# Expert rows added by DMA, routing weights folded into the hidden rows, and slot lists by scatter

### Which function is being tuned?

```python
# attention: 8 heads of 64; each token is mixed with the one before it
xq = (xn + xx * x_q) @ Wq.T          # xk, xv likewise; xx = previous token - xn
qb = 2 * schmitt_bits(xq) - 1        # a scan in time; kb likewise
sim = qb @ kb.T                      # causal
xo = softmax(sim) @ sigmoid(xv)
attn = emb1 * xo + emb0 * (1 - xo)
# mixture: 64 experts, 4 per token, F = 128, and two shared experts
topk_idx = top_k(logits + router_bias, 4)
w = scores[topk_idx] / (sum + 1e-8)  # combine[token, expert]
h = silu(xn @ Wg[e]) * (xn @ Wu[e])  # for every expert e
out = sum over e of (h * combine[:, e]) @ Wd[e]  + shared experts
```

### What does the change do?

The routing weight goes with the slot: a table in HBM, cleared first, gets for each pair the token's number and its weight by 64 indirect scatters that GpSimd issues (8 bytes for each of 128 rows); the table is read back and gives the rows to gather and, as a per-row factor, the weight in the product of the gate and up halves. The one-hot products are gone, and VectorE's routing arithmetic stands ahead of the second half of chunk 1. In attention GpSimd issues 64 indirect gathers that add the rows of `y_dram` onto `acc` in SBUF, those of the same tile one after the other, all at the start of the stage; its weighing and adding and VectorE's additions of the sums are gone. The head's result is added to `acc` once per two heads, after the rows of that chunk have landed.

```diff
+            sp.wait_ge(table_clear, 1)
+            sp.dma_start(table_dram.rearrange("(p s) r -> p (s r)", p=P), table[:, :, :].rearrange("p s r -> p (s r)")).then_inc(table_zero, 16)
...
+            sp.wait_ge(table_out, 16 * K * NT)
+            sp.dma_start(table[:, :, :].rearrange("p s r -> p (s r)"), table_dram.rearrange("(p s) r -> p (s r)", p=P)).then_inc(table_in, 16)
...
+            def enter_pairs(group):
+
+                pool.wait_ge(table_zero, 16)
+                pool.wait_ge(pair_ok, 1)
+                for j in range(group * NT, (group + 1) * NT):
+                    pool.indirect_dma_start(out=table_dram, out_offset=bass.IndirectOffsetOnAxis(ap=row_of[:, j // NT, j % NT:j % NT + 1], axis=0),
+                                            in_=pair[:, j // NT, j % NT, :], in_offset=None).then_inc(table_out, 16)
...
+                if c >= 2:
+                    enter_pairs(2 * c - 4)
                 input_low(3 * c + 2)
+                if c >= 2:
+                    enter_pairs(2 * c - 3)
...
-                own.step(pool.tensor_copy(idx_now[:, r:r + 1], idx[:, bass.ds(s, 1)]))
+                own.step(pool.tensor_copy(idx_now[:, r:r + 1], table[:, bass.ds(s, 1), 0:1].rearrange("p a r -> p (a r)")))
...
-            pool.wait_ge(part_out, 16 * NT)
-            pool.wait_ge(sh_ps, SLOTS)
-
-            pool.nop(nofuse=True).then_inc(combined, 1)
-            def experts_sums(m, more):
-                for q in range(TPC):
-                    if q == 1:
-                        scale_values(m, 1)
-                    if q == 3 and more:
-                        scale_values(m + 1, 0)
-
-                    tile = m * -TPC + (NT - TPC + q)
-                    own.step(pool.tensor_copy(idx_now[:, 0:K], sloti[:, bass.ds(tile, 1), :].rearrange("p t k -> p (t k)")))
-                    pool.wait_ge(combined, m * TPC + (q + 1))
-                    pool.nop(nofuse=True)
-                    for k in range(K):
+
+            def rows_of(n):
+
+                pool.wait_ge(acc_in[chunks[n]], 16)
+                for k in range(K):
+                    for q in range(TPC):
+                        t = chunks[n] * TPC + q
+                        at_least(pool, rows_in_tile[q], 16 * (n * K + k))
                         pool.indirect_dma_start(
-                            out=yrows[:, k, :], out_offset=None, in_=y_dram,
-                            in_offset=bass.IndirectOffsetOnAxis(ap=idx_now[:, k:k + 1], axis=0)).then_inc(yrows_in, 16)
-                    pool.wait_ge(yrows_in, m * (16 * K * TPC) + 16 * K * (q + 1))
-                    pool.wait_ge(rows_added, m * TPC + (q + 1))
-                    w = wgt[:, :, bass.ds(tile, 1)].to_broadcast([P, K, D])
-                    own.step(pool.tensor_tensor(yrows[:, :, :], yrows[:, :, :], w, ALU.mult))
-                    own.step(pool.tensor_tensor(yrows[:, 0:2, :], yrows[:, 0:2, :], yrows[:, 2:4, :], ALU.add))
-                    pool.tensor_tensor(ysum[:, q % 2], yrows[:, 0, :], yrows[:, 1, :], ALU.add).then_inc(combined, 1)
-
-            with own.loop(H // 2 - 1, TPC * 3) as m:
-                experts_sums(m, True)
-            experts_sums(H // 2 - 1, False)
+                            out=acc[:, t, :], out_offset=None, in_=y_dram,
+                            in_offset=bass.IndirectOffsetOnAxis(ap=sloti[:, t, k:k + 1], axis=0),
+                            compute_op=ALU.add).then_inc(rows_in_tile[q], 16)
+                    if n and k == 0:
+                        pool.nop(nofuse=True).then_inc(rows_ok, 1)
+
+            for n in range(NCH):
+                if n == NCH - 1:
+                    scale_values(1, 0)
+                rows_of(n)
+            for q in range(TPC):
+                pool.wait_ge(rows_in_tile[q], 16 * K * NCH)
+            pool.nop(nofuse=True).then_inc(rows_ok, 1)
+            scale_values(1, 1)
+            for m in range(2, H // 2):
+                scale_values(m, 0)
+                scale_values(m, 1)
...
-            for m in range(2):
-                trigger(m, 1)
-                shift_mix(m, 2)
+            trigger(0, 1)
+            shift_mix(0, 2)
...
-            def pair(n):
-
-                t, k = n // K, n % K
-                at_least(dve, list_ps, n - 7)
-                dve.tensor_scalar(list_a[:, n % 8, :], iota_s[:, :], lof[:, k, t:t + 1], None, ALU.is_equal)
-                dve.tensor_scalar(list_b[:, n % 8, :], iota_s[:, :], hif[:, k, t:t + 1], tok_i[:, t:t + 1],
-                                  ALU.is_equal, ALU.mult).then_inc(pair_ok, 1)
-
-            trigger(0, 2)
-            shift_mix(0, 3)
+            own.step(dve.tensor_tensor(pair[:, :, :, :].bitcast(F32)[:, :, :, 1], wgt[:, :, :],
+                                       wsum[:, :].unsqueeze(1).to_broadcast([P, K, NT]), ALU.mult))
...
-            trigger(1, 2)
-            shift_mix(1, 3)
...
+            dve.scalar_tensor_tensor(row_of[:, :, :], lof[:, :, :], float(SLOTS), hif[:, :, :], ALU.mult, ALU.add).then_inc(pair_ok, 1)
+
+            trigger(1, 1)
+            shift_mix(1, 2)
+            for m in range(2):
+                trigger(m, 2)
+                shift_mix(m, 3)
 
             dve.wait_ge(eid_ps, 1)
             dve.tensor_copy(eid_row[:, :], psum[0:1, 6, 0:P]).then_inc(eidrow_ok, 1)
-
-            def pairs_of(m, n):
-                for j in list_share(m, n):
-                    pair(j)
-
-            pairs_of(0, 0)
             for m in range(2):
-                trigger(m, 3, lambda n: pairs_of((m * DC + n + 1) // DC, (n + 1) % DC))
-            for n in range(1, DC):
-                pairs_of(2, n)
-            dve.wait_ge(list_ps, K * NT)
-            dve.tensor_copy(idx[:, :], psum[:, 4, 0:P]).then_inc(idx_ok, 1)
...
-                dve.tensor_tensor(hb[:, kind], psum[:, 1 + kind, F:2 * F], sg[:, kind], ALU.mult).then_inc(h_ok[kind], 1)
+                if kind == 0:
+                    share = table[:, :, :].bitcast(F32)[:, bass.ds(s, 1), 1:2].rearrange("p a r -> p (a r)")
+                    dve.scalar_tensor_tensor(hb[:, kind], psum[:, 1 + kind, F:2 * F], share, sg[:, kind], ALU.mult, ALU.mult).then_inc(h_ok[kind], 1)
+                else:
+                    dve.tensor_tensor(hb[:, kind], psum[:, 1 + kind, F:2 * F], sg[:, kind], ALU.mult).then_inc(h_ok[kind], 1)
...
-            def add_rows(m, q):
-
-                tile = m * -TPC + (NT - TPC + q)
-                dve.wait_ge(combined, m * TPC + (q + 2))
-                dst = acc[:, bass.ds(tile, 1), :].rearrange("p a d -> p (a d)")
-                dve.tensor_tensor(dst, dst, ysum[:, q % 2], ALU.add).then_inc(rows_added, 1)
...
-                dve.tensor_tensor(xo[:, :, :], o[:, :, 0:DH], rden[:, :].unsqueeze(2).to_broadcast([P, TPC, DH]), ALU.mult).then_inc(o_read, 1)
+                dve.tensor_tensor(xo[:, c, :, hh * DH:(hh + 1) * DH], o[:, :, 0:DH], rden[:, :].unsqueeze(2).to_broadcast([P, TPC, DH]),
+                                  ALU.mult).then_inc(o_read, 1)
                 dve.wait_ge(o_read, m * NU + (v + 1 + SUMS_FREE))
-                dst = acc[:, c * TPC:(c + 1) * TPC, bass.ds(m * (2 * DH) + hh * DH, DH)]
-                dve.tensor_tensor(dst, dst, xo[:, :, :], ALU.add).then_inc(unit_ok, 1)
-                dve.wait_ge(unit_ok, m * NU + (v + 1))
+                if hh:
+                    n = chunks.index(c)
+                    dve.wait_ge(rows_ok, n + 1)
+                    dst = acc[:, c * TPC:(c + 1) * TPC, bass.ds(m * (2 * DH), 2 * DH)]
+                    dve.tensor_tensor(dst, dst, xo[:, c], ALU.add).then_inc(unit_ok, 1)
+                    dve.wait_ge(unit_ok, m * NCH + (n + 1))
```

More of the change, by code:

```diff
@@ L41 @@
 SLOTS = NT * NS
-SCORES_FREE, PROBS_FREE, SUMS_FREE, ROWS_FREE = 2, 4, 2, 2
-LIST_SHARE = [[5] * DC, [5] * DC, [8, 8, 8, 0]]
-assert sum(map(sum, LIST_SHARE)) == K * NT
+SCORES_FREE, PROBS_FREE, SUMS_FREE = 2, 4, 2
 WCOLS = DC * 2 * F + D
@@ L90, in loop @@
         self.base, self.n = outer + trips * per_trip, 0
[L93 to L97, removed]
 def slot_steps(step, loop):
@@ L126, in build @@
         v_dram = nc.dram_tensor("v_dram", [H, P, NT, VW], F32, kind="Internal").ap()
+        table_dram = nc.dram_tensor("table_dram", [P * SLOTS, 2], U32, kind="Internal").ap()
         y_slots = y_dram.rearrange("(s p) d -> s p d", p=P)
@@ L134, in build @@
         iota_e = sb("iota_e", [P, E])
-        iota_s = sb("iota_s", [P, P], F16)
         tok_i = sb("tok_i", [P, NT])
@@ L166, in build @@
         lof = sb("lof", [P, K, NT])
-        idx = sb("idx", [P, SLOTS], U32)
-        idx_now = sb("idx_now", [P, 2 * K], U32)
+        pair = sb("pair", [P, K, NT, 2], U32)
+        row_of = sb("row_of", [P, K, NT], U32)
+        table = sb("table", [P, SLOTS, 2], U32)
+        idx_now = sb("idx_now", [P, 4], U32)
         psum = ctx.enter_context(nc.psum_tensor("psum", [P, 8, CH], F32))
@@ L172, in build @@
             reg_b = sb("reg_b", [P, NT * D], phase=front)
-            reg_c = sb("reg_c", [P, 4608], phase=front)
```

(120 more changed lines are left out.)

### Where does the old version spend its time?

One profiled execution on the slowest core, in us unless ns is written; L12 is line 12 of the kernel. 1 busy time (PEld: TensorE's weight loads), 2 busy tenths in 40 slices (PEclk: granted clock), 3 DMA queues, 4 the chain that ended last, 5 costly groups with the idle time before them and its releaser, 6 DMA issues.

```text
span 1370.2 us, 23500 instructions
## 1 busy us (share of the span) xinstructions
PE 1194.4 (87%) x7014; PEld 910.3 (66%) x7014; DVE 1093.4 (80%) x1705; ACT 818.1 (60%) x1479; POOL 571.1 (42%) x441
## 2 busy tenths in 40 slices
PE   5868762888999999999999999999888898988988
PEld 5656541567889888889888888888534444444444
DVE  7999999877777767777767676666669989999887
ACT  4233220147667666677666666666667667777776
POOL 4854614132323222222223222332277676666672
PEclk9878886899999999999999999999889999999999
DMA  9500101339888888888878877877723222213231
GB/s 351 149 31 32 62 0 62 146 111 352 268 275 276 257 278 281 265 277 267 270 261 280 279 257 249 268 269 264 232 83 94 62 61 61 81 42 86 67 121 64
DMA packets 91303, 246.33 MB, mean 180 GB/s; under 512 B 11648, under 2 KB 30208, under 8 KB 90880
## 3 DMA queue, kind: packets, MB, share of 16 engines
q1 hardware_dynamic: 75904, 195.50, 39.6%
q0 software_dynamic: 15360, 50.34, 15.1%
HBM read 187.02 MB, written 58.79 MB: 179 GB/s over the span
## 4 chain that ended last, share of the span: by engine, by line
PE 32%; DMA 19%; issue 12%; DVE 10%; ACT 5%; SPq 2%; DVEq 0%; ACTq 0%; POOL 0%; POOLq 0%
PE psum L846 25%; DMA eraw<-wexperts 17%; DVE pl L1333 5%; PE psum L1002 3%; ACT ew_r L693 2%; PE psum L919 2%; ACT ysb L726 1%; SPq L366 1%; DMA acc<-part_dram 1%; DVE ph L1332 1%; SPq L433 1%; ACT ph L798 1%; PE psum L932 1%; PE psum L1005 1%; DVE acc L1307 1%
## 5 line engine op out<-in xcount | busy, mean ns | idle before, releaser
L1230 DVE TENSOR_TENSOR ew_r<-eraw,ew_r 128x1024 fp32r<-128x1024 f32 (+1 forms) x256 | 244.7, 956 | 175.0 <-ACT ew_r L693 174.3
L693 ACT ACTIVATE ew_r<-eraw 128x1024 fp32r<-128x1024 f32 (+1 forms) x256 | 217.1, 848 | 109.8 <-DMA eraw<-wexperts 90.4
L1333 DVE TENSOR_TENSOR pl<-pf,ph 128x1024 fp32r<-128x1024 f32 (+1 forms) x160 | 251.4, 1601 | 33.8 <-ACT ph L798 29.0
L846 PE MATMUL psum<-ph,v_r 128*65 128x512 f32 (+3 forms) x640 | 218.0, 390 | 41.1 <-DVE pl L1333 40.6
L553 POOL COPY idx_now<-idx 128x1 uint32 (+1 forms) x128 | 58.5, 457 | 391.9 <-PE psum L919 363.1
L846 PE MATMUL psum<-ew_r,xT_r 128*128 128x256 f32 x1536 | 217.5, 292 | 1.4 <-DVE xT_r L1240 1.4
L796 ACT ACTIVATE pf<-psum 128x1024 f32<-128x1024 f32 (+1 forms) x160 | 150.6, 944 | 109.2 <-PE psum L1005 54.0
L846 PE MATMUL psum<-sw_r,xst_r 128*128 128x256 f32 x1536 | 215.1, 290 | 0.5
L846 PEld LDWEIGHTS psum<-ew_r,xT_r 128*128 128x128 f32 x1536 | 193.8, 193 | 13.5 <-DVE xT_r L1240 1.8
L846 PEld LDWEIGHTS psum<-sw_r,xst_r 128*128 128x128 f32 x1536 | 192.0, 191 | 2.0 <-DVE sw_r L1235 1.9
L555 POOL DMA_INDIRECT xg<-xn_dram,idx_now x128 | 137.7, 1076 | 99.3 <-POOL idx_now L553 94.6
(11 more groups left out here) (165 smaller groups left out, 1994.3 us busy)
## 6 DMA issues: line engine op xcount, KB each, us to landing
eraw<-wexperts SPq DMA_DIRECT2D x128, 768.0 KB, 6.2
y_dram<-ysb SPq DMA_DIRECT2D x128, 256.0 KB, 3.2
sraw<-wshared SPq DMA_DIRECT2D x8, 768.0 KB, 8.4
v_dram<-vals SPq DMA_DIRECT2D x4, 1040.0 KB, 6.7
vraw<-v_dram SPq DMA_DIRECT2D x8, 520.0 KB, 4.9
reg_b<-x SPq DMA_DIRECT2D x4, 1024.0 KB, 9.7
xn_dram<-reg_b SPq DMA_DIRECT2D x4, 1024.0 KB, 8.3
xT_dram<-xnT SPq DMA_DIRECT2D x16, 256.0 KB, 3.7
```

The lines of the kernel that those rows point to most:

```text
L693: act.activation(ew_r[f % 2][:, 0, cols], eraw[:, f % 4, cols], ACT.Copy).then_inc(done, 1)
L846: mm = pe.matmul(dst, lhs[a], rhs[b], start=first and n == 0, stop=last and n == 2)
L1230: dve.tensor_tensor(ew_r[f % 2][:, 1, cols], eraw[:, f % 4, cols], as_f32(ew_r[f % 2][:, 0, cols]), ALU.subtract).then_inc(done, 1)
L1333: dve.tensor_tensor(pl[:, n % 4, :, o:CH], pf[:, n % 4, :, o:CH], as_f32(ph[:, n % 4, :, o:CH]), ALU.subtract).then_inc(p_low, 1)
```

### How long did it take before?

| what | value |
|---|---|
| time, median of 3 runs | 1385.02 us (1381.79 to 1385.85) |
| span of the profiled execution | 1370.2 us |
| TensorE busy | 1194.4 us (87%) |
| VectorE busy | 1093.4 us (80%) |
| ScalarE busy | 818.1 us (60%) |
| GpSimd busy | 571.1 us (42%) |

### Did it help?

Run time went up by 0.87%.

The changed kernel takes 1394.94 us (median of 9 runs, 1391.0 to 1396.81), the kernel before 1381.79 us beside it (9 runs, 1378.1 to 1391.94). The ratio is 1.0087, with a 95% interval of 1.006 to 1.0115: slower by about 0.9%. The profiled span after is 1388.9 us.

A forecast was written before the change was run, and what follows sets the result against it. VectorE, held up by GpSimd, was taken to bound attention before the change, ScalarE with TensorE after it. Sum: 1385 - 85 (attention) + 30 (front) + 15 (stall) = 1345 us, 8 times in 10 between 1300 and 1400.

The forecast's parts named there:

- The front 30 us later: Front, slot lists: 64 scatters at 1.21 us issue, 77 us, bring the table back near 320 us; about 30 us more.
- VectorE freed from GpSimd's arithmetic: Attention: without GpSimd's weighing and sums, VectorE's subtraction falls from 249 to about 177 us; VectorE has some 100 us less.
- Attention 85 us shorter at 1.85 us for a pair of score tiles, paced by ScalarE and TensorE: Attention: 160 pairs at 1.85 us, about 300 us in place of 385, so 85 us less.
- A stall of 15 us in the first pass, behind the issue of 64 adding gathers: Attention's first pass, some 85 us, wants all 64 gathers, which need at least 77 us of issue: about 15 us lost.
- The rival that would have made the kernel slower, adding transfers that stall the first pass: Attention: adding transfers over 2.5 us each instead of 1.2 stall the first pass some 95 us; about 1425 us; slower 0.23.

### Why was the prediction wrong?

The kernel was forecast to be faster, at 1345 us, with a chance of 0.72 for faster and 0.23 for slower. It is slower, 1394.94 us against 1381.79, by a ratio of 1.0087. The main cause is the time that GpSimd needs to issue the indirect transfers one after another, in both places that the change touches. In the front its 64 scatters put the first expert gather from 291.2 to 323.5 us, a loss of 32 us. In attention its 64 adding gathers need 132 us, the first pass waits about 47 us for them or for what is queued behind them, and of the about 61 us that the lighter VectorE gains only 14 us are left. Between 1075 and 1160 us the issue of these gathers is 71% of the chain that ended last, and their landing 7%.

- **The front 30 us later: right.** The gather stands 32 us later. With the front changed alone the kernel took 1411.63 us, a ratio of 1.0228. With half of the scatters left out it took 1370.82 us, and the gather was back at 292.0 us. The forecast had the first pairs entered near 205 us, 77 us of issue and some 25 us of subtractions in between, and the table back near 320 us; the trace has 206 us, 86 us (1.05 us for a scatter on average, and 0.30 us to the next) and 26 us, and GpSimd reads the table at 321.5 us. The last 32 scatters stand behind 17 us of work for the last projection, which GpSimd takes up at 254 us.
- **VectorE freed from GpSimd's arithmetic: right in mechanism and size.** Its subtraction for the low parts fell from 249.0 us (158 recorded) to 180.9 us (160), 177 forecast. The Trainium skill, "SBUF — State Buffer", section "SBUF: two separate sides", says that VectorE operations with two inputs in SBUF and GpSimd operations that read SBUF lock each other out of a shared port for a whole instruction. The trace agrees: the subtraction takes 1.23 us alone, 2.65 us while GpSimd weighs and adds before the change, and 1.23 us again beside the issue of gathers after it.
- **Attention 85 us shorter at 1.85 us for a pair of score tiles, paced by ScalarE and TensorE: too much by about 24 us.** With VectorE not waiting for the rows at all, attention took 342 us with an 11.5 us wait for GpSimd's scaling left in it, so about 331 us without waits, 61 us less than the 392.4 before. TensorE set the pace: it was busy for all 80 us of a window at full clock, at 1.98 us per pair, and ScalarE for 69. The 1.85 us came from ScalarE's share; 160 pairs at 0.13 us more are 21 of the 24 us.
- **A stall of 15 us in the first pass, behind the issue of 64 adding gathers: this is the step that failed.** The trace shows 37.3 us of waiting for the values of the second pass and 9.5 us for the last rows, 47 us in all. The forecast set at least 77 us of issue, at a plain gather's 1.21 us, against a first pass of 85 us; by these figures nothing would wait, so the 15 us was not worked out from them. Measured, an adding gather took 1.69 us to issue on average, 1.54 us at best, with 0.30 us to the next, so that 64 took 132 us. The first stood 10 us after attention's start, when the accumulator's load had landed, and the last had landed 146 us after that start. The first pass, longer than forecast too, needed the last rows 99 us after attention's start (at 1110 us in the trace, its wait of 37 us taken off), which leaves the 47. With the same gathers but no addition the kernel took 1361.8 us, 33 us less. With VectorE adding the head's result to a tile of its own, and so not waiting for the rows, it took 1356.36 us, 40 us less than the 1396.58 us of the same order of work with the wait.
- **Not foreseen: which instruction would wait.** The values of the second pass are scaled by GpSimd behind 48 gathers, and this wait of 37 us comes first. It isn't a cause by itself: with this scaling moved ahead of the later gathers the kernel took 1396.58 us, with 41 us of waits for the rows in place of it.
- **The rival that would have made the kernel slower, adding transfers that stall the first pass: right in kind.** It was priced for transfers of over 2.5 us, with a 95 us stall and 1425 us. At 132/64 = 2.06 us each they stalled it by 47 us, and that and the front were enough, since the gain was smaller than forecast.

The sum with the measured terms: -61 + 47 + 32 = +18 us, the 18.7 us between the two profiled spans; the medians differ by 13 us. Neither wrong term turns the sign alone: the forecast's sum with the stall at 47 us is 1377 us, with the gain at 61 us 1369 us. With attention changed alone the kernel took 1364.41 us, a ratio of 0.985, with the wait still in it.

What stays open is why the issue of an adding gather is longer, and whether the DMA engines would have brought the rows in time if it were not. VectorE's work is not the reason: from 1085 to 1113 us, with VectorE idle, each took 1.54 us all the same. GpSimd waited only 2.8 us for earlier gathers to land, but the DMA engines were busy at a share of 0.92 meanwhile.

### What carries over to other kernels?

Work that is taken off an engine and put into indirect DMAs is not free: count each as a slot in the queue of the engine that issues it (here 1.3 us for a scatter or a plain gather and 1.85 us for an adding one), and lay this queue out against the first moment at which its result is needed, with what stands behind it. A burst of transfers that together fit well into a stage can still miss the deadline of the stage's first pass; spreading the deadlines (one chunk's rows per pass, as the old code did) or starting earlier are ways to try; no run here tried them. When one wait is removed and the time stays, look for the wait that took its place before calling the first one harmless.

### What did the runs show of the hardware that was not expected?

- An adding gather of 128 rows of 2 KB takes GpSimd 1.54 us at best, the same gather without the addition 0.94 us. The queue of GpSimd's DMAs had 21504 packets with the addition and 17408 without: 64 more for each of the 64 gathers. The Trainium skill, "Perfetto Trace Analysis", section "Per-instruction lifecycle: what the profiler-reported window actually captures", says that the recorded end of such an instruction is the end of writing its descriptors, not of the transfer; the trace agrees, with 1.54 us recorded and a median of 5.7 us from issue to landing.
- A scatter of 8 bytes for each of 128 rows costs GpSimd as much as a gather of 2 KB rows: 0.958 us against 0.977 us in the medians of the changed kernel. Between these two the bytes don't show in the price.
- In the part of attention with the waits of the first pass, TensorE was busy for 102 of 145 us and its granted clock was 0.83; in the rest of attention, busy for 223 of 233 us, it was 0.98. These are means over the two levels of 1.2 and 2.4 GHz.
